# A pipelined cross-attention layer: the shift's transpose into another bank, ahead of the values' product, and maxima and exponentials over pairs of banks

## The chip, the cores and the metric

One core of one Trainium2 chip runs the whole kernel. The metric is device time in microseconds (us), start to end of one launch. The engines are TensorE (PE), VectorE (DVE), ScalarE (ACT), GpSimd (POOL), and SyncE (SP), which only issues transfers.

## The reference

`x` is (128, 128, 256) and `ctx` is (128, 128, 256), float32: 128 sequences of 128 tokens with 256 features, 16 heads of 16.

```python
Q = relu(x @ Wq + bq);  K = relu(ctx @ Wk + bk);  V = relu(ctx @ Wv + bv)
scores = einsum('hbqd,hbkd->hbqk', Q_, K_) / 4        # per head
scores = where(key_masks == 0, NEG, scores)           # keys whose K is all zero
scores = where(tril == 0, NEG, scores)                # causal
out = einsum('hbqk,hbkd->hbqd', softmax(scores), V_)
out = x + relu(out @ Wo + bo)
return (out - mean) / (std + 1e-8)                    # over the 256 features
```

## The kernel before, in words

**Groups and slots.** Everything is written as a software pipeline of slots. Slot n starts sequence n and does a later stage for earlier ones: queries and keys of part of a group in slot n (`project_qk`; four slots make the two halves of Q and the two of K of a group of G = 4 sequences), values of sequence n - 2 (`project_v`), scores of n - 7 (`scores`), transposed scores, exponentials and weighted values of n - 9 (`scores_t`, `weighted_v`), the output projection of n - 16 (`project_out`). `run_slots` runs 24 slots written out, a loop of 12 rounds of 8 slots, and the rest written out again. Work that comes once in four slots is tied to r = n modulo 4, called the kind of the slot here. Each engine has its own `slot`, which fixes its order of work; engines wait for one another on counting semaphores, and each engine is in order.

**Why two sets of scores.** The queries and keys are split into bf16 parts, stacked over the partitions (`stack_q`, `stack_k`), so that one 128-row matmul gives a head's scores to nearly float32. `scores` writes queries by keys into `s_bank`, whose row maxima VectorE takes (`row_max`, 4 heads in a bank). The maxima, negated and cut into two bf16 parts (`shift_of`), form the shift. It has to stand in two rows of `stack_q`, so it goes: transpose on TensorE (`transpose_shift`, into a corner of `misc_bank`), copy by VectorE (`shift_rows`, at the start of the next slot), transfer by SyncE into `stack_q` (L384). Two slots after its scores, `scores_t` computes keys by queries with the shift inside the matmul, ScalarE takes the exponential from `st_bank` into `probs` (L664), and `weighted_v` multiplies with the values.

**Banks.** The eight banks of PSUM are `s_bank` x2, `st_bank` x2, `pv_bank`, `qk_bank`, `v_bank` and `misc_bank`. The last holds the output projection, the key sums and the transposed shift, so these three wait for each other. `qk_bank` holds the query or key projection until ScalarE reads it out late in the slot (L694).

**Order on TensorE in a slot:** transposed scores of chunks 0 and 1 (a chunk is four heads, one bank); scores of chunks 0 and 1; key sums (kind 1 only); `project_qk`; transposed scores 2, 3; scores 2, 3; `project_out`; `project_v`; `weighted_v` of all four chunks; `transpose_shift`.

**Order on the others.** VectorE: copy of the shift, first bf16 part of the projection, maxima 0 and 1, then (after GpSimd's remainder of the last projection) statistics, the low part for the output projection, key masks, second bf16 part, maxima 2 and 3, the two small reductions of `shift_of`, `residual` with the statistics of the row, and in kind 1 the softmax reciprocals, which wait for a transfer. ScalarE: exponentials 0 and 1; high part for the output projection; read-out of `pv_bank`; splits of the inputs, values, normalisations; exponentials 2 and 3; read-out of `qk_bank`. GpSimd: the remainder (L945) and the third bf16 part (L953) of the projection, splits of the inputs, and the multiplication with the reciprocals (`scale_out`, L962) of sequence n - 15, which opens a group in kind 3, as the last work of the slot.

**The softmax denominators** are columns of `pv_bank`. Once a group is read out, SyncE gathers them (`den`, kind 1, L413), VectorE takes reciprocals, SyncE writes them to memory (`recip_dram`, kind 2, L389) and reads them back in four transfers that spread them over partitions (`broadcast`, kind 3, L375). The numerators (`o_all`) move in four transfers (kind 2, L366). SyncE also issues six transfers each for the query stack (kind 0) and the key stack (kind 1) at L360. All of these are one in-order queue.

Of the kernel before, what the change touches and what calls it, by code (L numbers as in the profile page):

```python
# [43 lines left out]
P = 128  # L44
NB = 128
# [37 lines left out]
class Slot:  # L83
# [11 lines left out]
    def chunks(self, value):  # L95
        return self.at(value, RING * NC)

# [29 lines left out]
def build(nc, xT, cT, x, wq, wk, wv, wo, bqk, bvo, mask_q, mask_k, wo_plain, out):  # L127
# [6 lines left out]
    with ExitStack() as ctx:  # L134
# [80 lines left out]
        s_bank = [bank(f"s_bank{j}") for j in range(2)]  # L215
        st_bank = [bank(f"st_bank{j}") for j in range(2)]
# [4 lines left out]
        shift_t = misc_bank[:].bitcast(BF16)[0:2 * NH, 0:P]  # L221
# [103 lines left out]
        def _(sp):  # L325
# [27 lines left out]
            def fill_stack(s, g, tensor):  # L353

                stack = (stack_q, stack_k)[tensor][g % 2]
                wait(sp, part3_done, s.seqs(G * g + 2 * tensor + 2), True)

                wait(sp, st_ready, s.chunks(NC * G * (g - 1)), True)
                for slot, m in enumerate((Q_PARTS, K_PARTS)[tensor]):
                    sp.dma_start(stack[slot:MASK_ROW:ROW_STEP, :, :], part(g, tensor, m)[:]).then_inc(stack_in[tensor][g % 2], 16)  # L360
# [17 lines left out]
            def slot(s):  # L378
# [7 lines left out]
                g = (n - 14) // G  # L386
                if r == 2 and s.has(g, NG):
                    wait(sp, recip_done, s.groups(g + 1), True)
                    sp.dma_start(recip_dram[g % 2].rearrange("(p t) -> p t", p=P), recip[:]).then_inc(recip_out, 16)  # L389

# [28 lines left out]
                if r == 2 and s.has(g, NG - 2):  # L419
                    numerators(s, g)  # L420
                if r == 2 and g == NG - 1:
                    broadcast(s, g)
# [27 lines left out]
        def _(pe):  # L450
# [5 lines left out]
            def project_qk(s):  # L456
# [8 lines left out]
                wait(pe, qk_evac, s.seqs(n))  # L465
                for j in range(6):
# [19 lines left out]
            def tail(scores_bank):  # L486


                return scores_bank[:].rearrange("p (h t) -> p h t", h=CH)[:, :, TAIL:P]

            def scores(s, c):
# [9 lines left out]
                wait(pe, max_done, s.chunks(NC * b + c - 1))  # L501
                for h in range(CH * c, CH * c + CH):
# [3 lines left out]
                pe.matmul(tail(s_bank[c % 2]), id_bf[:], tail_qk[:].unsqueeze(1).to_broadcast([P, CH, NT]),  # L506
                          start=False, stop=True).then_inc(s_ready, 1)

            def scores_t(s, c):
# [5 lines left out]
                wait(pe, exp_done, s.chunks(NC * b + c - 1))  # L515
                for h in range(CH * c, CH * c + CH):
# [3 lines left out]
                pe.matmul(tail(st_bank[c % 2]), id_bf[:], tail_kq[:].unsqueeze(1).to_broadcast([P, CH, NT]),  # L520
                          start=False, stop=True).then_inc(st_ready, 1)

            def weighted_v(s, b, c):

                wait(pe, exp_done, s.chunks(NC * b + c + 1))
# [10 lines left out]
            def transpose_shift(s):  # L536
# [10 lines left out]
            def key_sums(s, g):  # L547

                wait(pe, part1_done, s.seqs(G * (g + 1)))
                if s.has(s.n - LB - 1, NB):  # L550
                    wait(pe, shift_done, s.seqs(s.n - LB))
# [6 lines left out]
            def project_out(s):  # L558
# [3 lines left out]
                if s.has(s.n - LB - 1, NB):  # L562
                    wait(pe, shift_done, s.seqs(s.n - LB))
                elif s.has(b - 1, NB):
                    wait(pe, z_done, s.seqs(b))
# [10 lines left out]
            def slot(s):  # L576
                n, r = s.n, s.n % G
                for pair in range(2):
# [53 lines left out]
        def _(act):  # L632
# [22 lines left out]
            def slot(s):  # L655
                n, r = s.n, s.n % G
                for c in range(NC):
                    b = n - LC
                    if s.has(b, NB):
                        if c == 0 and b % G == 0:  # L660
                            wait(act, key_bias_done, s.at(2 * (b // G + 1), 4))
                        wait(act, st_ready, s.chunks(NC * b + c + 1))
                        wait(act, pv_ready, s.chunks(NC * (b - 1) + c + 1))
                        act.activation(probs[:, c, :], st_bank[c % 2][:], ACT.Exp,  # L664
                                       bias=key_bias[:, b % RING:b % RING + 1], scale=D ** -0.5).then_inc(exp_done, 1)
# [44 lines left out]
        def _(dve):  # L710
# [35 lines left out]
            def row_max(s, c):  # L746
                b = s.n - LB
                wait(dve, s_ready, s.chunks(NC * b + c + 1))
                if c == 0:
                    wait(dve, parts_done, s.seqs(b - 1))  # L750
                dve.tensor_reduce(row_top[:, b % 2, CH * c:CH * c + CH],  # L751
                                  s_bank[c % 2][:].rearrange("p (h k) -> p h k", k=P),
                                  AX.X, ALU.max).then_inc(max_done, 1)

            def shift_of(s):
                b = s.n - LB
                wait(dve, max_done, s.chunks(NC * (b + 1)))
# [8 lines left out]
            def shift_rows(s):  # L766
                b = s.n - LB - 1
# [4 lines left out]
            def key_masks(s, g):  # L772
                wait(dve, ksum_ready, s.groups(g + 1))
                wait(dve, exp_done, s.chunks(NC * G * (g - 1)))
# [5 lines left out]
            def residual(s):  # L780
# [3 lines left out]
                if b % G == 0:  # L784
# [3 lines left out]
                                         ALU.max, ALU.add).then_inc(z_done, 1)  # L788
                wait(dve, z_done, s.seqs(b + 1))
# [32 lines left out]
            def slot(s):  # L822
                n, r = s.n, s.n % G
                scored, shifted = s.has(n - LB, NB), s.has(n - LB - 1, NB)
# [27 lines left out]
                if r == 1 and s.has((n - 13) // G, NG):  # L852
                    reciprocals(s, (n - 13) // G)
# [175 lines left out]
```

## Time and profile before

| | before |
|---|---|
| median of 3 runs | 960.55 us (960.42 to 966.87) |
| the profiled execution | 968.15 us, span 966.4 us |
| TensorE matmul busy | 879.6 us (91%) |
| VectorE, ScalarE, GpSimd busy | 706.5 (73%), 660.6 (68%), 576.1 us (60%) |
| matmuls | 12162 |
| moved by transfers | 208.31 MB, 216 GB/s |

The span is the time from the first to the last instruction of the profiled execution; the device time adds what lies around it. "Busy" is the union of an engine's instructions; a matmul's end is modelled. One profiled execution gives all durations below; the three timed runs have no profile.

### The profile page before, as it was taken

To read this page: it belongs to the slowest core of one execution; us is meant where nothing else is said; L and a number is where in the kernel's file an instruction comes from. 1 tells how busy PE (TensorE), PEld (TensorE's weight loads), DVE (VectorE), ACT (ScalarE), POOL (GpSimd) and SP (SyncE) were. 2 spreads that over 40 slices of the span, in tenths; PEclk is the share of its full clock that TensorE was granted. 3 is DMA by queue.
4 is the path that set the end of the run, shared out by engine and by line. 5 is a ranking of instruction groups with operands and counts; after the bars stand their busy time and mean duration, and the time that the engine had idled before them with its cause. 6 is when DMAs were issued, how large, how long until landed. Compare 5 with 4: busy or idle time off the path is not lost.

```text
span 966.4 us, 35030 instructions
## 1 busy us (share of the span) xinstructions
PE 879.6 (91%) x12162; PEld 760.5 (79%) x12162; DVE 706.5 (73%) x1901; ACT 660.6 (68%) x1157; POOL 576.1 (60%) x500
## 2 busy tenths in 40 slices
PE   1679899999999999999999999999999999999862
PEld 1467788788888888888888888888888888888752
DVE  2155577777878887878778788878878788788853
ACT  2236576776767777777778677777777777777662
POOL 5754466566666665666666666665766666665112
PEclk9889999999999999999999999999999999999995
DMA  6866889988988899898888989888888999887652
GB/s 153 188 174 155 203 204 248 223 223 231 229 225 223 237 255 229 245 222 229 230 229 225 251 229 246 228 230 229 231 220 240 250 234 247 214 216 211 165 111 88
DMA packets 143648, 208.31 MB, mean 216 GB/s; under 512 B 25838, under 2 KB 61677, under 8 KB 143598
## 3 DMA queue, kind: packets, MB, share of 16 engines
q1 hardware_dynamic: 143598, 207.64, 84.3%
q8 instruction: 31, 0.51, 0.2%
q14 instruction: 19, 0.16, 0.1%
HBM read 68.19 MB, written 17.83 MB: 89 GB/s over the span
## 4 chain that ended last, share of the span: by engine, by line
PE 51%; DMA 27%; SPq 8%; issue 5%; ACT 3%; DVE 3%; POOL 2%; DVEq 0%; ACTq 0%; POOLq 0%
DMA den<-o_raw 12%; PE qk_bank L468 11%; DMA stack_q<-shift 10%; PE st_bank L517 8%; PE pv_bank L531 8%; PE s_bank L503 7%; PE misc_bank L572 5%; PE v_bank L482 5%; SPq L360 5%; DMA stack_k<-k_part 3%; PE st_bank L520 2%; PE s_bank L506 2%; ACT o_raw L678 1%; PE misc_bank L569 1%; ACT o_hi L670 1%
## 5 line engine op out<-in xcount | busy, mean ns | idle before, releaser
L664 ACT ACTIVATE probs<-st_bank,key_bias 128x512 f32<-128x512 f32 x512 | 325.0, 689 | 233.4 <-PE st_bank L520 233.4
L751 DVE TENSOR_REDUCE row_shift<-s_bank 128x4 f32<-128x512 f32 x512 | 329.2, 684 | 81.0 <-PE s_bank L506 78.0
L517 PE MATMUL st_bank<-stack_q,stack_k 128*128 128x128 bf16 x2048 | 177.3, 221 | 18.9 <-DMA stack_q<-shift 16.3
L517 PEld LDWEIGHTS st_bank<-stack_q,stack_k 128*128 128x128 bf16 x2048 | 128.4, 98 | 75.8 <-issue 44.0
L503 PE MATMUL s_bank<-stack_k,stack_q 126*128 126x128 bf16 x2048 | 176.8, 219 | 10.8 <-DMA stack_k<-k_part 6.3
L503 PEld LDWEIGHTS s_bank<-stack_k,stack_q 126*128 126x128 bf16 x2048 | 141.8, 98 | 15.8 <-issue 9.4
L531 PE MATMUL pv_bank<-probs,v_aug 128*32 128x128 f32 x4096 | 138.9, 276 | 0.2 <-ACT probs L664 0.2
L945 POOL TENSOR_TENSOR rest<-proj,q_part 128x512 f32<-128x512 f32 x64 | 74.3, 1162 | 83.6 <-DVE q_part L739 83.6
L953 POOL TENSOR_TENSOR q_part<-rest,q_part 128x512 bf16<-128x512 f32 x64 | 74.9, 1170 | 82.2 <-DVE q_part L744 82.2
L962 POOL TENSOR_TENSOR o_all<-o_all,recip_all 128x256 f32<-128x256 f32 x128 | 93.7, 735 | 49.2 <-DMA recip_all<-recip_dram 49.1
L945 POOL TENSOR_TENSOR rest<-proj,k_part 128x512 f32<-128x512 f32 x64 | 74.6, 1165 | 80.7 <-DVE k_part L739 80.7
L506 PE MATMUL s_bank<-tail_qk,id_bf 128*128 128x152 bf16 x512 | 119.0, 232 | 0.0
L531 PEld LDWEIGHTS pv_bank<-probs,v_aug 128*32 128x32 f32 x4096 | 103.7, 109 | 18.3 <-ACT probs L664 0.9
L520 PE MATMUL st_bank<-tail_kq,id_bf 128*128 128x152 bf16 x512 | 117.5, 229 | 0.0
L953 POOL TENSOR_TENSOR k_part<-rest,k_part 128x512 bf16<-128x512 f32 x64 | 74.3, 1161 | 72.4 <-DVE k_part L744 72.4
L694 ACT ACTIVATE proj<-qk_bank,bias_qk 128x512 f32<-128x512 f32 x128 | 90.0, 703 | 37.0 <-PE qk_bank L468 37.0
L678 ACT ACTIVATE o_raw<-pv_bank,den_guard 128x512 f32<-128x512 f32 x128 | 88.1, 688 | 0.5 <-PE pv_bank L531 0.5
L572 PE MATMUL misc_bank<-w_hi,o_hi 128*128 128x256 f32 x256 | 84.3, 329 | 0.0
L703 ACT ACTIVATE z<-z,neg_mean_rstd,rstd 128x256 f32<-128x256 f32 x128 | 78.4, 616 | 8.3 <-DVE neg_mean_rstd L808 8.3
L482 PE MATMUL v_bank<-w_hi,cT_hi 128*128 128x256 f32 x256 | 83.5, 326 | 0.0
L929 POOL TENSOR_TENSOR xT_lo<-xT_raw,xT_hi 128x1024 fp32r<-128x1024 f32 x32 | 76.6, 2392 | 6.1 <-DVE w_lo L725 6.1
L933 POOL TENSOR_TENSOR cT_lo<-cT_raw,cT_hi 128x1024 fp32r<-128x1024 f32 x32 | 76.3, 2385 | 0.0
(93 smaller groups left out, 1948.7 us busy)
## 6 DMA issues: line engine op xcount, KB each, us to landing
stack_q<-q_part SPq DMA_DIRECT2D x192, 256.0 KB, 5.7
stack_k<-k_part SPq DMA_DIRECT2D x192, 256.0 KB, 5.4
xT_raw<-xT SPq DMA_DIRECT2D x32, 512.0 KB, 4.2
cT_raw<-cT SPq DMA_DIRECT2D x32, 512.0 KB, 6.0
x_rows<-x SPq DMA_DIRECT2D x32, 512.0 KB, 5.6
o_all<-o_raw SPq DMA_DIRECT2D x128, 128.0 KB, 4.6
recip_all<-recip_dram SPq DMA_DIRECT2D x128, 128.0 KB, 2.8
out<-z SPq DMA_DIRECT2D x32, 512.0 KB, 3.1
```

Source lines behind the costliest of these rows:

```text
L468: mm = pe.matmul(qk_bank[:], (w_hi, w_lo)[b][tensor][:, k, t * P:(t + 1) * P], src[a][:, k, :], start=(j == 0), stop=(j == 5))
L482: mm = pe.matmul(dst, src[a][:, k, tok(b)], (w_hi, w_lo)[c][2][:, k, :], start=False, stop=(j == 5))
L503: pe.matmul(s_bank[c % 2][:, (h % CH) * P:(h % CH + 1) * P], stack_q[g % 2][0:SHIFT_ROW, h, tok(b)], stack_k[g % 2][0:SHIFT_ROW, h, tok(b) ...
L506: pe.matmul(tail(s_bank[c % 2]), id_bf[:], tail_qk[:].unsqueeze(1).to_broadcast([P, CH, NT]), start=False, stop=True).then_inc(s_ready, 1)
L517: pe.matmul(st_bank[c % 2][:, (h % CH) * P:(h % CH + 1) * P], stack_k[g % 2][:, h, tok(b)], stack_q[g % 2][:, h, tok(b)], start=(h % CH == ...
L520: pe.matmul(tail(st_bank[c % 2]), id_bf[:], tail_kq[:].unsqueeze(1).to_broadcast([P, CH, NT]), start=False, stop=True).then_inc(st_ready, 1)
L531: mm = pe.matmul(pv_bank[2 * D * j:2 * D * (j + 1), c * P:(c + 1) * P], v_aug[:, b % RING, CH * c + j, :], probs[:, c, j * P:(j + 1) * P], ...
L572: mm = pe.matmul(dst, (o_hi, o_lo)[a][b % 2][:, k, :], (w_hi, w_lo)[m][3][:, k, :], start=False, stop=(j == 5))
L664: act.activation(probs[:, c, :], st_bank[c % 2][:], ACT.Exp, bias=key_bias[:, b % RING:b % RING + 1], scale=D ** -0.5).then_inc(exp_done, 1)
L751: dve.tensor_reduce(row_top[:, b % 2, CH * c:CH * c + CH], s_bank[c % 2][:].rearrange("p (h k) -> p h k", k=P), AX.X, ALU.max).then_inc(ma ...
L945: pool.tensor_tensor(rest[u % 2][:], proj[u % 2][:], part(g, tensor, 0)[:, t, :], ALU.subtract).then_inc(rest_done, 1)
L953: pool.tensor_tensor(part(g, tensor, 2)[:, t, :], rest[u % 2][:], part(g, tensor, 1)[:, t, :], ALU.subtract).then_inc(part3_done, 1)
```

## The change

Three things change together.

1. The transposed shift moves from `misc_bank` to `qk_bank`. `transpose_shift` now stands between `project_v` and `weighted_v`, waits for the read-out of `qk_bank` of the same slot in place of the residual, and VectorE copies the shift in the same slot, between the residual and its statistics. `project_qk` waits for that copy.
2. The reciprocals of all groups but the last move from the end of kind 1 to kind 2, ahead of the last maxima. Their transfer to memory moves, on SyncE, behind the context load and the numerators.
3. `s_bank` and `st_bank` become one tensor each over two neighbouring banks. VectorE takes a maximum, and ScalarE an exponential, over both banks at once; the semaphores count pairs.

```diff
-        s_bank = [bank(f"s_bank{j}") for j in range(2)]
-        st_bank = [bank(f"st_bank{j}") for j in range(2)]
+        s_pair = ctx.enter_context(nc.psum_tensor("s_pair", [P, 2 * 512], F32))
+        st_pair = ctx.enter_context(nc.psum_tensor("st_pair", [P, 2 * 512], F32))
+        s_bank = [s_pair[:, 512 * j:512 * (j + 1)] for j in range(2)]
+        st_bank = [st_pair[:, 512 * j:512 * (j + 1)] for j in range(2)]
-        shift_t = misc_bank[:].bitcast(BF16)[0:2 * NH, 0:P]
+        shift_t = qk_bank[:].bitcast(BF16)[0:2 * NH, 0:P]
...
         # SyncE, slot
-                if r == 2 and s.has(g, NG):
-                    wait(sp, recip_done, s.groups(g + 1), True)
-                    sp.dma_start(recip_dram[g % 2]..., recip[:]).then_inc(recip_out, 16)
...
                 if r == 2 and s.has(g, NG - 2):
                     numerators(s, g)
+                if r == 2 and s.has(g, NG):
+                    wait(sp, recip_done, s.groups(g + 1), True)
+                    sp.dma_start(recip_dram[g % 2]..., recip[:]).then_inc(recip_out, 16)
...
         # TensorE, project_qk
                 wait(pe, qk_evac, s.seqs(n))
+                if s.has(n - LB - 1, NB):
+                    wait(pe, shift_done, s.seqs(n - LB))
...
         # scores (scores_t alike, with exp_done and st_ready)
-                wait(pe, max_done, s.chunks(NC * b + c - 1))
+                if c % 2 == 0:
+                    wait(pe, max_done, s.pairs(2 * b + c // 2))
...
+                if c % 2 == 1:
+                    mm.then_inc(s_ready, 1)
...
         # transpose_shift
                 wait(pe, parts_done, s.seqs(b + 1))
-                if s.has(s.n - LW, NB):
-                    wait(pe, z_done, s.seqs(s.n - LW + 1))
-                elif s.n % G == 1 and s.has((s.n - 5) // G, NG):
-                    wait(pe, key_bias_done, s.at(2 * ((s.n - 5) // G + 1), 4))
+                if s.has(s.n, NB):
+                    wait(pe, qk_evac, s.seqs(s.n + 1))
...
         # key_sums and project_out: shift_done is replaced by z_done of the sequence before
...
         # TensorE, slot
                             project_v(s)
+                        if s.has(n - LB, NB):
+                            transpose_shift(s)
                         if s.has(n - LC, NB):
                             for c in range(NC):
                                 weighted_v(s, n - LC, c)
-                        if s.has(n - LB, NB):
-                            transpose_shift(s)
...
         # ScalarE, slot, in the loop over c
-                        wait(act, st_ready, s.chunks(NC * b + c + 1))
-                        wait(act, pv_ready, s.chunks(NC * (b - 1) + c + 1))
-                        act.activation(probs[:, c, :], st_bank[c % 2][:], ACT.Exp, ...)
+                        if c % 2 == 0:
+                            wait(act, st_ready, s.pairs(2 * b + c // 2 + 1))
+                            wait(act, pv_ready, s.chunks(NC * (b - 1) + c + 2))
+                            act.activation(probs[:, c:c + 2, :]..., st_pair[:], ACT.Exp, ...)
...
         # VectorE, row_max(s, pair)
-                dve.tensor_reduce(row_top[:, b % 2, CH * c:CH * c + CH],
-                                  s_bank[c % 2][:].rearrange("p (h k) -> p h k", k=P),
+                dve.tensor_reduce(row_top[:, b % 2, 2 * CH * pair:2 * CH * (pair + 1)],
+                                  s_pair[:].rearrange("p (h k) -> p h k", k=P),
...
         # VectorE, slot
-                if shifted:
-                    shift_rows(s)
                 if s.has(n - 1, NB):
                     first_part(s)
                 if scored:
                     row_max(s, 0)
-                    row_max(s, 1)
...
                     second_part(s)
+                if r == 2 and s.has((n - 14) // G, NG - 1):
+                    reciprocals(s, (n - 14) // G)
                 if scored:
-                    row_max(s, 2)
-                    row_max(s, 3)
+                    row_max(s, 1)
                     shift_of(s)
                 if s.has(n - LW, NB):
                     residual(s)
-                if r == 1 and s.has((n - 13) // G, NG):
-                    reciprocals(s, (n - 13) // G)
+                if scored:
+                    shift_rows(s)
+                if s.has(n - LW, NB):
+                    statistics(s)
+                if r == 1 and (n - 13) // G == NG - 1:
+                    reciprocals(s, NG - 1)
```

## Rows read from the trace of the kernel before

**Rows 1.** Busy time by stretch, sum of 14 stretches from 113.65 to 884.05 us.
```profile
sum 770.40, PE 751.52 PEld 656.09 DVE 611.25 ACT 569.94 POOL 493.64; mean PE 53.68 PEld 46.86 DVE 43.66 ACT 40.71 POOL 35.26
```
**Rows 2.** Timeline of PE, transposes of the shift: start, duration (us), engine, line.
```profile
342.13 0.22 PE L544 MATMUL misc_bank<-id_bf,row_shift 128*32 128x128 bf16 x1
348.93 0.22 PE L544 MATMUL misc_bank<-id_bf,row_shift 128*32 128x128 bf16 x1
...
417.30 0.22 PE L544 MATMUL misc_bank<-id_bf,row_shift 128*32 128x128 bf16 x1
```
**Rows 3.** List of waits, 300 to 700 us: total us, times, longest.
```profile
DVE recip L815 <- DMA den<-o_raw: 19.2, 14, 2.5
```
**Rows 4.** Chain of waits, 300 to 400 us: start, us, what.
```profile
323.98 5.08 DMA stack_q<-shift
```
**Rows 5.** Timeline, a slot of kind 0 that begins at 417.45 us.
```profile
420.88 0.23 PE L506 MATMUL s_bank<-tail_qk,id_bf 128*128 128x152 bf16 x1
...
421.14 1.29 DVE L751 TENSOR_REDUCE row_shift<-s_bank 128x4 f32<-128x512 f32 x2 [0.54 <-PE s_bank L506]
421.17 0.23 PE L506 MATMUL s_bank<-tail_qk,id_bf 128*128 128x152 bf16 x1
...
422.68 0.19 DVE L763 TENSOR_REDUCE row_shift<-row_shift 128x16 bf16<-128x32 f32 x1
422.78 0.28 PE L482 MATMUL v_bank<-w_hi,cT_lo 128*128 128x256 f32 x1
...
422.99 1.08 PE L531 MATMUL pv_bank<-probs,v_aug 128*32 128x128 f32 x32
...
423.89 0.22 PE L544 MATMUL misc_bank<-id_bf,row_shift 128*32 128x128 bf16 x1
424.04 0.40 PE L517 MATMUL st_bank<-stack_q,stack_k 128*128 128x128 bf16 x4
```
**Rows 6.** Timeline, end of the first slot with scores.
```profile
58.49 0.19 DVE L763 TENSOR_REDUCE row_shift<-row_shift 128x16 bf16<-128x32 f32 x1
...
58.73 0.23 PE L544 MATMUL misc_bank<-id_bf,row_shift 128*32 128x128 bf16 x1
```
**Rows 7.** Timeline, a slot of kind 3 that begins at 410.87 us.
```profile
415.98 0.71 ACT L694 ACTIVATE proj<-qk_bank,bias_qk 128x512 f32<-128x512 f32 x1
...
416.19 0.28 PE L482 MATMUL v_bank<-w_hi,cT_lo 128*128 128x256 f32 x1
```
**Rows 8.** Groups by line and shape, 300 to 700 us: busy us, mean ns of one.
```profile
L751 DVE TENSOR_REDUCE row_shift<-s_bank 128x4 f32<-128x512 f32 x235 | 151.1, 684 | 33.3 <-PE s_bank L506 31.9
L664 ACT ACTIVATE probs<-st_bank,key_bias 128x512 f32<-128x512 f32 x234 | 148.6, 690 | 102.0 <-PE st_bank L520 102.0
...
L648 ACT ACTIVATE cT_hi<-cT_raw 128x1024 fp32r<-128x1024 f32 x14 | 14.9, 1062 | 0.0
```
**Rows 9.** Timeline of SyncE's queue over kinds 1 to 3 of one group.
```profile
345.96 3.90 SPq L360 DMA_DIRECT2D stack_k<-k_part  x6
350.86 0.69 SPq L384 DMA_DIRECT2D stack_q<-shift  x1
351.77 0.34 SPq L389 DMA_DIRECT2D recip_dram<-recip  x1
...
352.90 3.73 SPq L366 DMA_DIRECT2D o_all<-o_raw  x4
...
357.65 2.45 SPq L375 DMA_DIRECT2D recip_all<-recip_dram  x4
```
**Rows 10.** Transfers, 300 to 700 us: KB each, median us from issue to landing.
```profile
recip_all<-recip_dram SPq DMA_DIRECT2D x60, 128.0 KB, 2.8
...
recip_dram<-recip SPq DMA_DIRECT2D x14, 32.0 KB, 4.9
```
**Rows 11.** Timeline of GpSimd at the start of a slot of kind 0.
```profile
362.46 0.72 POOL L962 TENSOR_TENSOR o_all<-o_all,recip_all 128x256 f32<-128x256 f32 x1
363.55 1.17 POOL L945 TENSOR_TENSOR rest<-proj,k_part 128x512 f32<-128x512 f32 x1 [0.36 <-DVE k_part L739]
```

More of the change, by code:

```diff
@@ L96, in chunks, with pairs @@
         return self.at(value, RING * NC)
+    def pairs(self, value):
+        return self.at(value, RING * 2)
     def seqs(self, value):
@@ L356, in fill_stack @@
                 wait(sp, part3_done, s.seqs(G * g + 2 * tensor + 2), True)
-                wait(sp, st_ready, s.chunks(NC * G * (g - 1)), True)
+                wait(sp, st_ready, s.pairs(2 * G * (g - 1)), True)
                 for slot, m in enumerate((Q_PARTS, K_PARTS)[tensor]):
@@ L505, in scores @@
                               start=(h % CH == 0), stop=False)
-                pe.matmul(tail(s_bank[c % 2]), id_bf[:], tail_qk[:].unsqueeze(1).to_broadcast([P, CH, NT]),
-                          start=False, stop=True).then_inc(s_ready, 1)
+                mm = pe.matmul(tail(s_bank[c % 2]), id_bf[:], tail_qk[:].unsqueeze(1).to_broadcast([P, CH, NT]),
+                               start=False, stop=True)
+                if c % 2 == 1:
+                    mm.then_inc(s_ready, 1)
             def scores_t(s, c):
@@ L514, in scores_t @@
                     wait(pe, shift_in[b % 2], s.at(16 * (b // 2 + 1), 16 * RING // 2))
-                wait(pe, exp_done, s.chunks(NC * b + c - 1))
+                if c % 2 == 0:
+                    wait(pe, exp_done, s.pairs(2 * b + c // 2))
                 for h in range(CH * c, CH * c + CH):
@@ L519, in scores_t @@
                               start=(h % CH == 0), stop=False)
-                pe.matmul(tail(st_bank[c % 2]), id_bf[:], tail_kq[:].unsqueeze(1).to_broadcast([P, CH, NT]),
-                          start=False, stop=True).then_inc(st_ready, 1)
+                mm = pe.matmul(tail(st_bank[c % 2]), id_bf[:], tail_kq[:].unsqueeze(1).to_broadcast([P, CH, NT]),
+                               start=False, stop=True)
+                if c % 2 == 1:
+                    mm.then_inc(st_ready, 1)
             def weighted_v(s, b, c):
-                wait(pe, exp_done, s.chunks(NC * b + c + 1))
+                wait(pe, exp_done, s.pairs(2 * b + c // 2 + 1))
                 if c == 0:
@@ L549, in key_sums @@
                 wait(pe, part1_done, s.seqs(G * (g + 1)))
-                if s.has(s.n - LB - 1, NB):
-                    wait(pe, shift_done, s.seqs(s.n - LB))
+                if s.has(s.n - 1 - LW, NB):
+                    wait(pe, z_done, s.seqs(s.n - LW))
                 for b in range(G):
@@ L561, in project_out @@
                 wait(pe, o_lo_done, s.seqs(b + 1))
-                if s.has(s.n - LB - 1, NB):
-                    wait(pe, shift_done, s.seqs(s.n - LB))
-                elif s.has(b - 1, NB):
+                if s.has(b - 1, NB):
                     wait(pe, z_done, s.seqs(b))
@@ L756, in shift_of @@
                 b = s.n - LB
-                wait(dve, max_done, s.chunks(NC * (b + 1)))
+                wait(dve, max_done, s.pairs(2 * (b + 1)))
                 wait(dve, shiftT_ready, s.seqs(b - 1))
@@ L773, in key_masks @@
                 wait(dve, ksum_ready, s.groups(g + 1))
-                wait(dve, exp_done, s.chunks(NC * G * (g - 1)))
+                wait(dve, exp_done, s.pairs(2 * G * (g - 1)))
                 dve.tensor_scalar(unmasked[:, bass.ds(s.at(G * g, RING), G)], key_sum, 0.0, None,
@@ L823, in slot @@
                 n, r = s.n, s.n % G
-                scored, shifted = s.has(n - LB, NB), s.has(n - LB - 1, NB)
-                if shifted:
-                    shift_rows(s)
+                scored = s.has(n - LB, NB)
                 if s.has(n - 1, NB):
```

21 lines of the change are left out of this document (12 added, 9 removed).

## The prediction

> **What bounds the kernel now.** I read the kernel by the slots of its loop. Between transposes of the shift, fourteen stretches of eight slots cover 770.4 us of the 966.4 us span; in them TensorE is busy 751.5 us (its matmul ends are modelled, so this overstates it), VectorE 611, ScalarE 570, GpSimd 494 [rows 1]: TensorE sets the pace and the others have room. An undisturbed slot takes 6.59 us from transpose to transpose (417.30 to 423.89), and 6.80 where the key sums are added (342.13 to 348.93) [rows 2, 5]. A group of four is then at best 3 x 6.59 + 6.80 = 26.57 us, and 28 groups 744.0. The excess, 770.4 - 744.0 = 26.4 us (0.94 a group), is all that the change can take back here. The wait list says where it starts: in slots of kind 1 (slot number modulo 4) VectorE stands at the end for the denominators' transfer, 14 times in 400 us, 1.4 us each [rows 3]. The copy of the shift is behind that wait, and the chain of waits shows the link to TensorE: a shift takes 5.1 us from issue to use [rows 4], against a slot of 6.6.
>
> **Moving the transpose: its price.** Let one slot of kind 0 stand for all [rows 5]. Its last score matmul starts at 421.17; the last matmul of the values' projection starts at 422.78 and these are 0.12 apart, so after the change TensorE is ready for the transpose at 422.90. What must the transpose wait for? Before, a maximum starts 0.26 after the start of the tail matmul that releases it (420.88 to 421.14). A maximum over two banks starts only on the second: 421.43. Its length lies between 1.07 us, two banks without the fixed part (2 x 512 elements at the rate below), and 1.29, two single ones. The 32-element reduction takes 0.19 and the 512-element one 0.684 [rows 5, 8], which is 1.03 ns per element; 0.684 + 512 x 1.03 ns = 1.21 us, which I take. It ends at 422.64. The two small reductions are done 0.44 after the maximum (422.43 to 422.87), so at 423.08. From their end to the transpose is 0.05: in the first scored slot, where TensorE really waits for them, they end at 58.68 and the transpose starts at 58.73 [rows 6]. So it starts at 423.13, and the weighted values 0.15 later (a transpose's own room, 423.89 to 424.04), at 423.28 instead of 422.99. That is 0.29 later; the 0.15 at the end of the slot is gone; the slot is 0.14 us longer. The same arithmetic gives 0.16 in kinds 1 and 3 and 0.09 in kind 2.
>
> The transpose now also needs the query/key bank read out by ScalarE. In kinds 0 to 2 that is early enough. In kind 3 a split of x and a normalisation stand ahead: the read-out runs from 415.98 to 416.69, and TensorE is ready at 416.19 + 0.12 = 416.31 [rows 7]. The exponential over a pair starts 0.29 later than its first bank did and lasts between 1.06 us (an activation over 1024) and 2 x 0.69 [rows 8]; at 1.12, near the lower end since it is one instruction too, the read-out ends where it did. The transpose starts at 416.76, the values 0.15 later instead of at 416.40 (0.09 after TensorE was ready), so kind 3 grows by 0.36 in place of 0.16. A group pays 0.14 + 0.16 + 0.09 + 0.36 = 0.75 us, 28 groups 21 us.
>
> The pairs take 117 x (2 x 0.69 - 1.12) = 30 us of rows from ScalarE in 400 us [rows 8], less from VectorE. Both idle in every slot and wait for scores, so I cost this at nothing; if that idle time were gone, it would be a gain. Releasing both banks together costs TensorE nothing either: it comes back to them over 2 us after the pair's last result, and a pair is read in 1.3. But the row speaks against the pair of maxima: bank by bank they ended at 422.43, as a pair at 422.64, and this 0.21 us lies on the path just priced. The Trainium skill has both sides (Perfetto Trace Analysis, Optimizing Scalar/DVE Operations): grouping helps a saturated engine, but "If Scalar/Vector aren't saturated, but are causing bubbles on other engines, breaking up instructions may allow work to be completed sooner." By the first alone the pairs would bring the sum down; by the second, with which the row agrees, they cost 112 x 0.21 = 24 us at most once TensorE waits, and that is in the sum.
>
> **What it takes back.** The copy of the shift ends some 0.3 us ahead of the next slot rather than 0.3 us inside it, and the wait for the denominators no longer stands ahead of it. The slot of kind 2 that began at 348.93 + 0.15 = 349.08 had its shift issued at 350.86; SyncE had ended the key stack's six transfers at 345.96 + 3.90 = 349.86 [rows 9]. The shift will go at 349.96 and land 5.1 later, at 355.1, ahead of the slot that needs it (355.8). In kind 1 the queue is behind the query stack's six transfers and the shift gains less, about 0.9. The reciprocals stand in kind 2 ahead of the second maxima, some 3.4 us into the slot, when the denominators are long there and VectorE would have waited for scores: nothing. I leave 0.1 us a group for late landings, so 26.4 - 3 = 23.4 us come back.
>
> **What is late next.** On SyncE the reciprocals' transfer moves behind the context load and the four transfers of the numerators. In this group it went at 351.77 and the numerators ended at 352.90 + 3.73 = 356.63 [rows 9]. After the change the shift goes 0.9 earlier, the transfer's own 0.5 falls out from before the numerators, and it goes 3.1 to 3.5 us later than it did. It lands after 4.9 us, each broadcast after 2.8 [rows 10]. Before, the queue reached the broadcasts at 357.65, 0.98 after 351.77 + 4.9; this margin is used up and the broadcasts go 2.2 to 2.5 us later. The last was issued 0.6 before 360.10, at 359.5, and landed by 362.3; GpSimd first multiplies with it at 362.46 [rows 11], 0.1 us into the slot of kind 0 (that began near 362.34, two slots of 6.6 after 349.08). The longer slots give back 0.45. So the multiplication now starts about 1.6 us into that slot. Behind it on GpSimd is the next remainder (1.17 [rows 11]), and for that VectorE waits ahead of the low part for the output projection, the second part and the second maxima. For VectorE's two operations after the remainder I take 0.85, two casts of 0.42. The chain has 0.72 + 1.17 + 0.85 = 2.75 us of work and must be done when the last scores are there, 421.43 - 417.45 = 4.0 us into the slot: 1.25 us of room. Landings scatter by about 0.6, and 1.6 against 1.25 is then 0.45 us on average, 12.6 us over 28 groups. The two ends of the run I take as even (15 more transposes cost 2 us, some of their stalls go).
>
> **Sum.** 21 + 12.6 - 23.4 = +10.2 us. Against the profiled execution's 968.15 us (span 966.4) that is 978.3. The median of the runs is 960.55, 7.6 lower, so I forecast 970 us.
>
> **Rivals.** (1) The broadcast decides, and the kernel is clearly slower. Its place is the first slot of each group, its price one us for each us that the last broadcast lands over 1.25 us into it. Should the transfers take 0.6 us more than I took, that is 28 x 0.55 = 15 us more: 985 us. For it: the reciprocals' transfer now follows five others in the queue. Against it: VectorE and ScalarE have other slack in that slot. (2) Faster: the maxima over a pair are as short as their lower bound, the read-out in kind 3 ends 0.2 us earlier, so transposes cost 0.3 us a group (8 us), and the broadcasts stay inside their room: 8 - 23 = -15, so 945 us. For it: each price above is a difference of tenths, against stalls that are certain. Against: the gate is the last score, and it doesn't move. (3) The change doesn't remove the stalls, because the queue's six stack transfers and not the reciprocals set the shifts' issue. Then only some 10 us come back: 21 + 12.6 - 10 = 23, so 984 us. Against it: the queue stood free for 1 us before the shift in kind 2.
>
> **Chances.** Forecast 0.48, (1) 0.22, (2) 0.22, (3) 0.08. A measurement of this kernel can tell about 1%, 9.6 us, from no change. The forecast's own range, 959 to 980, crosses that bound, and I put 0.30 of it within and 0.18 beyond: faster 0.22, within 1% 0.30, slower 0.48. The range of 8 in 10 is 946 to 988: it reaches to the rivals' centres and leaves out their tails.
>
> **What would show it.** Right: TensorE idle for 0.2 us ahead of each transpose, released by the small reduction, and 0.4 by the read-out in kind 3; slots without stalls for the shift; no wait of VectorE for denominators; the reciprocals' transfer 5.8 us into kind 2 and GpSimd idle ahead of the multiplication that opens a group. Wrong: transposes that don't wait (2), a kind 0 over 7.5 us (1), shifts that still hold the score matmuls (3).

## The result, and the profile after

The changed kernel takes 989.65 us (median of 4 runs, 987.54 to 992.45) against 963.71 for the kernel before in the same comparison (4 runs, 960.42 to 967.81): a ratio of 1.0268, 95% interval 1.0226 to 1.0310, so slower by 2.7%. I had forecast 970 us, slower, in a range of 946 to 988. The direction is right, the time lies 1.65 us above the range, and, as the runs below show, the sum came as near as it did because two of its terms erred in opposite directions.

The page of the changed kernel (engine, busy us, share of the span, instructions; groups with busy us, mean ns of one, idle time ahead of them; a kind of transfer with KB and us to landing):
```profile
span 988.1 us, 33781 instructions
...
PE 889.5 (90%) x12162; PEld 763.8 (77%) x12162; DVE 698.1 (71%) x1645; ACT 622.4 (63%) x901; POOL 580.5 (59%) x500
...
L672 ACT ACTIVATE probs<-st_pair,key_bias 128x1024 f32<-128x1024 f32 x256 | 285.8, 1116 | 294.7 <-PE st_pair L529 292.9
L759 DVE TENSOR_REDUCE row_shift<-s_pair 128x8 f32<-128x1024 f32 x256 | 313.5, 1225 | 177.4 <-PE s_pair L512 175.3
```
Against [rows 8] the pairs last 1.116 and 1.225 us, where I took 1.12 and 1.21: ScalarE is 38 us less busy than before (622.4 against 660.6), VectorE 8 us less, and TensorE does the same 12162 matmuls in a span 22 us longer. The work that was saved was not on the path.

A slot of kind 0 in the timeline of the changed kernel, to be laid beside [rows 5]:
```profile
428.67 0.23 PE L512 MATMUL s_pair<-tail_qk,id_bf 128*128 128x152 bf16 x1
428.94 1.23 DVE L759 TENSOR_REDUCE row_shift<-s_pair 128x8 f32<-128x1024 f32 x1 [0.65 <-PE s_pair L512]
...
430.20 0.17 DVE L767 TENSOR_REDUCE row_shift<-row_shift 128x16 bf16<-128x16 f32 x1
430.27 0.28 PE L487 MATMUL v_bank<-w_hi,cT_lo 128*128 128x256 f32 x1
430.40 0.19 DVE L771 TENSOR_REDUCE row_shift<-row_shift 128x16 bf16<-128x32 f32 x1
430.72 0.23 PE L553 MATMUL qk_bank<-id_bf,row_shift 128*32 128x128 bf16 x1 [0.17 <-DVE row_shift L771]
430.85 1.08 PE L542 MATMUL pv_bank<-probs,v_aug 128*32 128x128 f32 x32
```
TensorE stands idle for the reduction ahead of the transpose, as foreseen: the transpose starts 2.05 us after the last score matmul (1.96 forecast), and the weighted values begin 2.18 after it where they began 1.82 after it before. The next slot begins at 431.87, only 1.02 us after the weighted values, with nothing behind them; before, it began 1.05 after them with a transpose in between [rows 5]. So moving the transpose away freed 0.03 us, not 0.15. In kind 3 it waits for the read-out instead:
```profile
423.00 0.69 ACT L702 ACTIVATE proj<-qk_bank,bias_qk 128x512 f32<-128x512 f32 x1
...
423.74 0.23 PE L553 MATMUL qk_bank<-id_bf,row_shift 128*32 128x128 bf16 x1 [0.35 <-ACT proj L702]
```
Waits from 300 to 700 us (total us, times, longest):
```profile
PE qk_bank L553 <- DVE row_shift L771: 7.5, 43, 0.2
...
PE qk_bank L553 <- ACT proj L702: 4.7, 14, 0.3
POOL o_all L976 <- DMA recip_all<-recip_dram: 4.4, 10, 0.7
```
In these 400 us no wait of TensorE for a shift is left and none of VectorE for the denominators [rows 3]; in the 112 slots of the loop's stretches there is one, of 2.75 us at 180 us. From transpose to transpose, the median slots of kinds 0 to 3 take 6.93, 7.14, 6.93 and 7.08 us (112 slots; before 6.59, 6.80, 6.79, 7.05, with stalls in kinds 2 and 3). Those 112 slots cover 790.5 us, 20.0 more than [rows 1]. The start before them is 3.2 us shorter; the last seven slots take 44.4 us instead of 39.0. In them TensorE waits for paired exponentials, once a slot, which is a part of the 5.4 us:
```profile
910.49 0.40 PE L526 MATMUL st_pair<-stack_q,stack_k 128*128 128x128 bf16 x4 [0.79 <-ACT probs L672]
```

### The profile page after: what moved, and what is told of

It reads as the page before. It is cut to its first block, busy times and chain, and to the rows that moved or that the text cites. A ratio compares the mean times of both kernels' runs of the same rounds, so it can differ in the third digit from the quotient of the medians.

```text
span 988.1 us, 33781 instructions
## 1 busy us (share of the span) xinstructions
PE 889.5 (90%) x12162; PEld 763.8 (77%) x12162; DVE 698.1 (71%) x1645; ACT 622.4 (63%) x901; POOL 580.5 (59%) x500
## 4 chain that ended last, share of the span: by engine, by line
PE 56%; DVE 17%; ACT 11%; issue 6%; DMA 4%; SPq 4%; POOL 2%; ACTq 1%; POOLq 0%; DVEq 0%
PE qk_bank L473 14%; DVE row_shift L759 12%; PE pv_bank L542 12%; PE st_pair L526 11%; PE s_pair L509 9%; ACT probs L672 3%; PE st_pair L529 3%; PE qk_bank L553 3%; PE s_pair L512 3%; DVE row_shift L771 2%; DVE row_shift L767 2%; ACT o_raw L686 2%; ACT proj L702 2%; SPq L365 2%; ACT xT_hi L648 1%
## 5 line engine op out<-in xcount | busy, mean ns | idle before, releaser
L672 ACT ACTIVATE probs<-st_pair,key_bias 128x1024 f32<-128x1024 f32 x256 | 285.8, 1116 | 294.7 <-PE st_pair L529 292.9
L759 DVE TENSOR_REDUCE row_shift<-s_pair 128x8 f32<-128x1024 f32 x256 | 313.5, 1225 | 177.4 <-PE s_pair L512 175.3
L526 PE MATMUL st_pair<-stack_q,stack_k 128*128 128x128 bf16 x2048 | 176.1, 221 | 9.7 <-ACT probs L672 7.0
L526 PEld LDWEIGHTS st_pair<-stack_q,stack_k 128*128 128x128 bf16 x2048 | 128.7, 98 | 68.6 <-issue 57.0
L509 PE MATMUL s_pair<-stack_k,stack_q 126*128 126x128 bf16 x2048 | 175.0, 219 | 4.0 <-DMA stack_k<-k_part 4.0
L509 PEld LDWEIGHTS s_pair<-stack_k,stack_q 126*128 126x128 bf16 x2048 | 142.2, 97 | 5.9 <-issue 4.8
L976 POOL TENSOR_TENSOR o_all<-o_all,recip_all 128x256 f32<-128x256 f32 x128 | 99.7, 782 | 65.0 <-DMA recip_all<-recip_dram 64.4
L512 PE MATMUL s_pair<-tail_qk,id_bf 128*128 128x152 bf16 x512 | 118.5, 231 | 0.0
L529 PE MATMUL st_pair<-tail_kq,id_bf 128*128 128x152 bf16 x512 | 117.3, 229 | 0.0
L542 PEld LDWEIGHTS pv_bank<-probs,v_aug 128*32 128x32 f32 x4096 | 106.7, 109 | 4.1 <-ACT probs L672 0.3
```

The source lines that it names most:

```text
L509: pe.matmul(s_bank[c % 2][:, (h % CH) * P:(h % CH + 1) * P], stack_q[g % 2][0:SHIFT_ROW, h, tok(b)], stack_k[g % 2][0:SHIFT_ROW, h, tok(b) ...
L512: mm = pe.matmul(tail(s_bank[c % 2]), id_bf[:], tail_qk[:].unsqueeze(1).to_broadcast([P, CH, NT]), start=False, stop=True)
L526: pe.matmul(st_bank[c % 2][:, (h % CH) * P:(h % CH + 1) * P], stack_k[g % 2][:, h, tok(b)], stack_q[g % 2][:, h, tok(b)], start=(h % CH == ...
L529: mm = pe.matmul(tail(st_bank[c % 2]), id_bf[:], tail_kq[:].unsqueeze(1).to_broadcast([P, CH, NT]), start=False, stop=True)
L542: mm = pe.matmul(pv_bank[2 * D * j:2 * D * (j + 1), c * P:(c + 1) * P], v_aug[:, b % RING, CH * c + j, :], probs[:, c, j * P:(j + 1) * P], ...
L672: act.activation(probs[:, c:c + 2, :].rearrange("p c t -> p (c t)"), st_pair[:], ACT.Exp, bias=key_bias[:, b % RING:b % RING + 1], scale=D ...
```

## The experiments

The runs are lettered a to l. The theories. **Placement**: TensorE's wait ahead of the weighted values is the loss. **Pairing**: the pairs are. **Queue**: the reciprocals' later transfer is (my rival 1). Against my own step "what it takes back" a fourth came up on the way, **backlog**: a shift waits for the bytes queued ahead of it, so an earlier issue brings less than I counted. Every run was timed beside the kernel before; ratios are to that, with a 95% interval. The kernel before had medians of 963.7 to 967.3 us in the four comparisons, so between runs of different comparisons (a to d, e to h, i to l, and the changed kernel's own) the ratios say more than the microseconds. Times scatter by about 1%, so I read nothing into less than some 4 us.

### 1. Take the changed kernel apart

Run a, the transpose back behind the weighted values:
```diff
-                        if s.has(n - LB, NB):
-                            transpose_shift(s)
                         if s.has(n - LC, NB):
                             for c in range(NC):
                                 weighted_v(s, n - LC, c)
+                        if s.has(n - LB, NB):
+                            transpose_shift(s)
```


> The changed kernel with the transpose back behind the weighted values, all else kept (its bank, the copy in the same slot, the pairs, the reciprocals in kind 2). Placement theory: the 0.3 to 0.5 us by which each slot of the changed kernel is longer than 6.6 us is the wait of TensorE for the last maxima and small reductions, so it goes: a group of four takes 26.6 to 26.8 us instead of 28.1, and the run 945 to 955 us. Pairing theory (pairs hold both banks and that is the loss): 980 or more. Queue theory (reciprocals and their transfer come late): 980 or more.

Measured: 982.23 us, ratio 1.012 (1.005 to 1.019). The wait at the transpose is gone (kinds 1 and 2 have medians of 6.81 and 6.59, their undisturbed values), but kind 3 is 7.22 and kind 0 6.77. From 300 to 700 us TensorE now waits 9.2 us for shifts, and it waited none before this edit. The run is 7 us shorter than the changed kernel, 1.5% by the ratios: placement alone (945 to 955) fails, and between pairing and queue (980 or more for both) this run doesn't decide.

Run b, maxima and exponentials bank by bank again (four `row_max` and four activations, the semaphores count banks), transpose ahead:
```diff
-                dve.tensor_reduce(row_top[:, b % 2, 2 * CH * pair:2 * CH * (pair + 1)],
-                                  s_pair[:].rearrange("p (h k) -> p h k", k=P), ...
+                for c in (2 * pair, 2 * pair + 1):
+                    dve.tensor_reduce(row_top[:, b % 2, CH * c:CH * c + CH],
+                                      s_bank[c % 2].rearrange("p (h k) -> p h k", k=P), ...
```


> The changed kernel with maxima and exponentials bank by bank again; the transpose stays ahead of the weighted values, the reciprocals in kind 2. Placement theory: the reductions end 0.22 us sooner, the transpose hardly waits in kinds 0 to 2 (slots 6.7 to 6.75 and 6.95 in kind 1) and still for the read-out in kind 3 (7.05), and the last seven slots lose their waits of 0.6 to 0.8 us for the exponentials; 962 to 968 us. Pairing theory: below 955. Queue theory: 985.

Measured: 971.48 us (10 runs), ratio 1.003 (1.000 to 1.006). Eighteen us come back (23 by the ratios), and the slots of kinds 1 and 2 are 6.91 and 6.69. That is 3 us above the range of placement and well below the 985 of the queue; pairing's "below 955" fails.

Run c, only the maxima bank by bank:

> As the run before, but only the maxima bank by bank; the exponentials stay in pairs. If the maxima are what pairing costs in the loop: within 3 us of the run with both by bank inside the loop, plus the 4 to 5 us that the last slots wait for paired exponentials: 966 to 972 us. If the exponentials cost: near 989.

Measured: 972.56 us (10 runs), ratio 1.007 (1.003 to 1.011); medians 6.75, 6.91, 6.69, 7.08. So it is the maxima: with the transpose ahead of the weighted values, pairing them costs 17 us (989.65 to 972.56; 19 by the ratios). Pairing the exponentials costs about 1, less than can be told from the scatter.

Run d, only the reciprocals moved, on the kernel before:

> The kernel before with only the reciprocals in kind 2 and their transfer behind the numerators. Placement theory: VectorE no longer stands for the denominators, the copy of the shift is 0.9 to 1.4 us earlier in kind 2, most of the 26 us of stalls go, 940 to 950 us. Queue theory: the reciprocals' transfer comes 3 us later and GpSimd waits for the broadcast, 975 or more. As I predicted it: between, with 0.45 us a group lost to the broadcast, some 952 us.

Measured: 986.39 us (5 runs, 978.5 to 987.7), ratio 1.017 (1.012 to 1.022). This one part, by itself, makes the kernel 1.7% slower; the whole change makes it 2.7% slower. The placement range (940 to 950) and my own 952 both fail, the queue's 975 or more holds. The profiled execution, 978.5 us, is the fastest of the five, so the trace shows only some 10 of these 19 us. VectorE's wait for the denominators is gone, and yet kind 3 went from a mean of 7.07 to 7.40. Shifts are issued 0.9 us earlier in kind 2 (median 1.18 after the transpose of kind 1, before 2.04) and take longer: where the chain of waits runs through one, it takes 5.5 to 8.5 us, against 5.1 to 6.0 before. And SyncE and GpSimd stand for what comes late, from 300 to 700 us (SyncE stood 0.6 us for this transfer before):
```profile
SPq L114 <- DMA recip_dram<-recip: 39.1, 15, 3.8
...
POOL o_all L962 <- DMA recip_all<-recip_dram: 19.0, 15, 1.8
```

### 2. What holds the shifts

Run e, the kernel of run d with lighter transfers (it leaves three of the six parts of each stack stale; the matmuls are the same):
```diff
                 for slot, m in enumerate((Q_PARTS, K_PARTS)[tensor]):
+                    if s.n >= 12 and slot >= 3:
+                        sp.dma_start(stack[slot:slot + 1, :, :], part(g, tensor, m)[0:8, :, :])...
+                        continue
```


> The kernel with only the reciprocals moved (its kind 3 slots stand at 7.4 us, behind shifts that were issued earlier and landed 6.4 to 7.4 us later), and with three of the six transfers of each stack cut from 256 KB to 16 KB from the fourth group on (those parts of the scores are left stale): 1.4 of 6.5 MB a group less. Backlog theory (a shift waits behind the bytes queued before it, so issuing it earlier gains nothing): shifts land in under 5 us, kind 3 falls to 6.6, GpSimd's wait for the broadcast shrinks too, and the run takes 940 to 950 us. Issue-order theory (SyncE's place in its list decides): kind 3 stays over 7.1 and the run over 970.

Measured: 943.24 us, ratio 0.976 (0.970 to 0.982). Nearly every slot is at its undisturbed 6.59 or 6.81 and by the medians a group takes 26.57 us, the bound that I had worked out from [rows 2] (26.70 in the mean). Run l, the same cut on the kernel before:

> The kernel before with three of the six transfers of each stack cut from 256 KB to 16 KB from the fourth group on (those parts of the scores are left stale). Backlog theory: the shifts still go late, behind the denominators, but land in 4 us or less, and most stalls go: kind 3 at 6.6 to 6.7, 940 to 948 us. If VectorE's wait for the denominators set the stalls, as I predicted: kinds 2 and 3 stay near 7.05 and the run over 958.

Measured: 934.31 us, ratio 0.969 (0.962 to 0.975), below the range that I had given the backlog theory; every stall in the loop is gone, and a group takes 26.57 us in the mean.

Its transfers from 300 to 700 us:
```profile
q1 hardware_dynamic: 54411, 74.17, 69.2%
...
recip_dram<-recip SPq DMA_DIRECT2D x15, 32.0 KB, 1.4
```
The reciprocals' 32 KB land in 1.4 us instead of 4.9 [rows 10], with the queue's share of the 16 engines down from 89.4% to 69.2%. And VectorE no longer waits for the denominators, though its order of work is that of the kernel before, where this wait took 19.2 us [rows 3]. So that wait and TensorE's stalls have one cause behind both, the bytes in the queue. This is the backlog theory, with limits. Run l alone doesn't part load from issue time, since with VectorE's wait gone its shifts also go 0.8 us earlier (1.2 us after the transpose of kind 1, before 2.0); run e against run d does, as both issue at 1.2. The kernel before agrees: over 27 groups its slot of kind 3 begins the later the later the key stack's six transfers have landed (correlation 0.89). Experiment 3 shows that the issue still counts for something. And the reciprocals' move costs some 7 to 9 us even with the light queue (run e against run l). The Trainium skill says that each transfer engine works off its descriptors in the order of its ring (DMA: Bandwidth & Descriptors, Queues, rings and completion order); an 8 KB shift behind six of 256 KB is that case, and these two runs agree.

### 3. The move of the reciprocals where slots are short

Run g, bank by bank, the transpose in the middle of the weighted values, where its input has been there for 0.3 to 0.6 us, and the reciprocals as in the kernel before, but behind the copy of the shift:
```diff
                         for c in range(NC):
+                            if c == 2 and s.has(n - LB, NB):
+                                transpose_shift(s)
                             if s.has(n - LC, NB):
                                 weighted_v(s, n - LC, c)
...
         # VectorE: shift_rows, statistics, then
+                if r == 1 and s.has((n - 13) // G, NG):
+                    reciprocals(s, (n - 13) // G)
         # SyncE, kind 2: recip_dram directly behind the shift, ahead of cT_raw and the numerators
```


> The changed kernel with maxima and exponentials bank by bank, the transpose between the second and third chunk of the weighted values, where its input is ready, and the reciprocals as in the kernel before, but behind the copy of the shift. Placement theory: no wait at the transposes of kinds 0 to 2, slots of 6.6 to 6.7; the shift is copied before VectorE stands for the denominators. Backlog theory: the stalls in kind 3 (7.0 to 7.4) stay, so 960 to 968 us, as before. If issue time decided: 945 to 950.

Measured: 952.37 us, ratio 0.984 (0.978 to 0.990), faster than both kernels, and between the ranges of backlog (960 to 968) and of issue time (945 to 950). Slots of kinds 0 to 2 are at 6.59, 6.81 and 6.58 (median), kind 3 at 6.83. Run i, the same with the reciprocals moved:

> The fastest kernel so far (bank by bank, transpose in the middle of the weighted values, reciprocals as before; 952 us) with one difference: the reciprocals and their transfer moved as in the changed kernel. If the move is a loss of its own wherever the slots are short, SyncE stands at the broadcasts and GpSimd for them, and it takes 968 to 985 us. If the move is harmless, 950 to 955.

Measured: 987.25 us, ratio 1.023 (1.016 to 1.029). One step, the reciprocals' move, costs 35 us here, a little more than the range had. SyncE's queue shows how. First run g, the 952 us kernel, from the end of a key stack to the next query stack:
```profile
402.33 0.69 SPq L389 DMA_DIRECT2D stack_q<-shift  x1
403.24 0.34 SPq L394 DMA_DIRECT2D recip_dram<-recip  x1
...
407.94 0.70 SPq L389 DMA_DIRECT2D stack_q<-shift  x1
408.79 2.50 SPq L380 DMA_DIRECT2D recip_all<-recip_dram  x4
```
and then the one with the move:
```profile
414.00 3.19 SPq L371 DMA_DIRECT2D o_all<-o_raw  x4
417.36 0.85 SPq L423 DMA_DIRECT2D recip_dram<-recip  x1
419.99 0.69 SPq L389 DMA_DIRECT2D stack_q<-shift  x1
424.43 2.46 SPq L380 DMA_DIRECT2D recip_all<-recip_dram  x4
```
Its SyncE issues nothing from 420.68 to 424.43, and its list of waits says what for:
```profile
SPq L117 <- DMA recip_dram<-recip: 43.3, 14, 4.6
```
3.1 us in each group, against 2.4 us in 400 us for the 952 us kernel. All that stands behind it, the store, the next shift, the loads and the query stack, is held back and then comes in a rush. On GpSimd the wait for the broadcast is 17.2 us and TensorE waits 14.1 us for shifts in the same stretch, up to 1.8 at once (3.0 in the 952 us kernel). My rival 1 named the place and the sign, but it had only the wait of GpSimd; that SyncE itself would stand in line I had priced at nothing.

Run f, run d with the transfer half-way between:
```diff
                 if r == 2 and s.has(g, NG - 2):
-                    numerators(s, g)
+                    numerators(s, g, range(0, 2))
                 if r == 2 and s.has(g, NG):
                     ... recip_dram transfer
+                if r == 2 and s.has(g, NG - 2):
+                    numerators(s, g, range(2, CH))
```


> The kernel with only the reciprocals moved, but their transfer to memory goes after two of the four numerators and not after all four. If the late broadcast costs what I gave rival 1, it is 1.3 to 1.7 us earlier, GpSimd's 19 us of waits in 400 us fall under 8, kind 0 falls from 6.84 to about 6.65, and the run gains 5 to 10 us on the kernel with all four ahead. If the broadcast costs nothing: the same time.

Measured: 971.12 us (11 runs, 968.9 to 981.1), ratio 1.005 (1.002 to 1.009). Fifteen us less than with all four numerators ahead (5 to 10 expected), and kind 0 fell from a mean of 6.84 to 6.66 as expected, with GpSimd's wait at 9.5 us. The transfer was issued 2.0 us earlier and took 5.9 us to land instead of 4.2, so most of the earlier issue was lost again to the queue. But the profiled execution, 981 us, is the slowest of its runs and shows kind 3 longer (7.71 against 7.40), so which stalls the other runs lost stays open.

### 4. The same move in the changed kernel, and pairs where nothing waits

Run j:

> The changed kernel with the reciprocals and their transfer back where they were. In the changed kernel GpSimd waited for the broadcast only 4.4 us in 400 and slots of 7 us leave the transfers time, so the move costs it little: 983 to 989 us. If the move is the loss: below 975.

Measured: 985.43 us, ratio 1.022 (1.015 to 1.028). Only 4 us, which the scatter allows to be nothing: with slots of 7 us the move hardly shows, and slots keep medians of 6.90, 7.15, 6.92 and 7.08.

Run k:

> The 952 us kernel with maxima and exponentials over pairs. Where nothing waits for the last maximum within the slot, pairs should cost the loop nothing and only the last seven slots 4 to 6 us: 955 to 959 us. If pairs cost by themselves as they do in the changed kernel (17 us): 968 or more.

Measured: 951.43 us, ratio 0.986 (0.980 to 0.993). The last seven slots take 41.4 us instead of 38.4 in run g, but the whole run is no slower than bank by bank (952.37), and so it is below the 955 to 959 expected. The 17 us of the changed kernel are gone, with the same paired maxima.

### 5. What room does a transpose take?

Run h:

```diff
                                 weighted_v(s, n - LC, c)
+                            if s.has(n - LB, NB) and s.has(n - LW, NB):
+                                wait(pe, z_done, s.seqs(n - LW + 1))
+                                pe.transpose(misc_bank[:].bitcast(BF16)[0:2 * NH, 0:P], shift_parts..., id_bf[:])
```


> The changed kernel with a second transpose of the same parts into a free corner of the output projection's bank, behind the weighted values, where the kernel before had its own. As I predicted it, a transpose there costs 0.15 us: every slot 0.15 longer, 17 us, 1006 us. By the changed trace, where the slot ends 1.02 us after the first weighted value with no transpose behind it against 1.05 with one, the room is nearly all drain that is paid anyway: 0.03 us a slot, 993 us.

Measured: 990.05 us against 989.65 without it. A slot of it:
```profile
426.34 1.08 PE L542 MATMUL pv_bank<-probs,v_aug 128*32 128x128 f32 x32
427.21 0.22 PE L610 MATMUL misc_bank<-id_bf,row_shift 128*32 128x128 bf16 x1
427.36 0.40 PE L526 MATMUL st_pair<-stack_q,stack_k 128*128 128x128 bf16 x4
```
The next slot starts 1.02 us after the weighted values, as in the slot without the extra transpose shown above. Over the undisturbed slots of the loop it is 1.01 without one (changed kernel), 1.02 or 1.04 with one (run h) and 1.05 in the kernel before. Behind these float32 products a transpose costs 0.01 to 0.04 us, not 0.15, and the run shows no difference.

## Why the prediction was wrong, point by point

- **What bounds the kernel.** TensorE's order of work, and 26.57 us a group at best: right, runs e (by its medians) and l sit on it. But I read the excess of 26.4 us as VectorE's wait for the denominators and its late copy. The first is itself caused by the queue's load (run l has the old order and no wait), and removing it by the move alone (run d) made the kernel slower.
- **The transposes' price** was mis-sized: 0.75 us a group foreseen, 28.08 - 26.57 = 1.51 measured by the medians, 42 us against 21. Two terms failed. "The 0.15 at the end of the slot is gone": only 0.03 went in the traces (0.01 to 0.03 by run h); 0.12 x 4 = 0.48 us a group. And the 0.05 us from the small reduction to the transpose [rows 6] is 0.13 in the loop (430.59 to 430.72), 0.08 x 3 = 0.24 us a group. [rows 6] show a slot that is written out, and in the changed kernel it is 0.05 in nearly every written-out slot too (7 to 22 and 120 to 134), but 0.13 in every slot of the loop, 24 to 119, of kinds 0 to 2. What makes it longer in the loop is open. With 0.75 these make 1.47 of the 1.51. Kind 2 is the furthest off, 0.34 against 0.09: it was priced from a slot in which the output projection had started 0.09 us late, behind VectorE (354.71 - 352.80 = 1.91 us from the last score matmul to the weighted values, 1.82 in kind 0). The gate, the durations of the pairs and the read-out in kind 3 (0.36 foreseen, 0.49 measured, the difference being the 0.12) were right.
- **The pairs.** That the saved engine time is worth nothing and the paired maxima "24 us at most once TensorE waits" was right: 17 us with the wait (run c), nothing without it in the loop (run k). So the price was due where TensorE waited for the end of that very instruction. So the Trainium skill's sentence on breaking up instructions (Perfetto Trace Analysis, Optimizing Scalar/DVE Operations) held in the changed kernel and cost nothing to disregard in run k.
- **"What it takes back", 23.4 us,** came true in the trace (26, less the 4 of that one stretch), but for another reason, and so by luck. Shifts are no longer waited for because a slot of 7 us leaves the transfers time. Run j has the reciprocals back and no such stall either; runs a, d and i have the earlier copy and short slots, and the stalls are back (9.2, 10.8 and 14.1 us of TensorE's waits for shifts in 400 us, 6.0 before). The step failed where it took a transfer's 5.1 us as fixed: it is 5.5 to 8.5 in run d, issued earlier into the backlog. My rival 3 was nearest to this, with a chance of 0.08: it had the six stack transfers as the cause, but through the shifts' issue and not their landing.
- **The late broadcast, 12.6 us,** didn't appear in the changed kernel. The transfer went late as foreseen (6.1 us into the slot of kind 2, before 2.7), but landed after 3.2 us rather than 4.9, with the queue's share down from 89.4% to 85.2% in the longer slots, and GpSimd lost 0.3 us a group at most, inside its room. SyncE stood 22.5 us in 400 for that transfer here too, 1.6 us a group, and the slots of 7 us hid it. Where slots are short the move costs 35 us (run i against g), and there SyncE's own wait, of 3.1 us a group, heads the queue that comes late.
- **The ends** I took as even. The last seven slots lost 5.4 us. About 3 are the pairs' (run k against g, 41.4 and 38.4; the changed kernel against run b, 44.4 and 41.9): without `project_qk` between them, a second pair of banks can't be filled until the first is read out, and that was visible in the diff. The rest is open; run d, without pairs, has 41.8.
- So 21 + 12.6 - 23.4 = 10.2 us stands against 42 + 0 - 26 + 4 (one stretch with a stall of 2.75 us and what follows) = 20 us in the loop, and +2 at the ends: +22 in profiled executions, 26 by medians (963.71 to 989.65). That the time lies only just above the range is luck: 21 us too little for the transposes stand against 12.6 too much for the broadcast. The range left the size of the transposes' own price out: rival 2 had it smaller, none larger.

The two faults are not additive. From the 951 and 952 us kernels, the transpose put ahead of the weighted values gives 985 (run j against k, both with pairs), the reciprocals' move 987 (run i against g), and both 990. The first makes slots so long that the second hides in them. Undoing just one of them, as runs a and j do, would have cleared either of suspicion.

**Not settled.** By which stalls run d and run f differ, and what adds to run d in its slower executions; how much of run i's 35 us is SyncE's wait and how much the rush behind it; and the 12 us by which run g beats the kernel before I put down to the copy of the shift ahead of the denominators' wait, but transpose position, copy and bank changed together there.

## What to carry to other kernels

An instruction put earlier on the engine that sets the pace pays for every wait that its new place exposes: find the chain behind its input, and move it only to a place behind the end of that chain (here the middle of the weighted values, not ahead of them). On a transfer queue that is 90% busy, time to landing is a result of the load, not a constant: an earlier issue may gain nothing, and a wait in the issuing queue holds back all behind it. When two changes are made at once, undo each from the slow kernel and add each to the fast one, since one loss can hide the other.

## What the runs showed of the hardware that I had not expected

- Behind 128-column float32 products (`weighted_v`, 32 matmuls), the next bf16 matmul starts 1.01 us after the first of them in the changed kernel, and 1.02 or 1.04 with a 128-column bf16 transpose between (run h; 1.05 in the kernel before).
- From the end of a 0.19 us VectorE reduction, as the profile has it, to the transpose that it releases are 0.13 us in the slots of the loop (43 of 57 from 300 to 700 us, the others being gated by the read-out) and 0.05 in the same code written out. A score matmul released by the long reduction (L751) began 0.06 after it in the loop as well, so the loop alone is not the reason.
- Cutting 1.4 of 6.5 MB a group brought a 32 KB transfer behind an 8 KB shift from 4.9 to 1.4 us (run l), and behind the numerators from 4.2 to 3.6 (run e against d).
